# Moving waits, constants and filler products in a fused attention and mixture-of-experts layer

## What was changed

Five parts. TensorE multiplies a 128x128 tile of ones by itself 26 times before its first work and 3 times after the projections; for that the row of ones becomes a square. The cap tile is made later on GpSimd, and its semaphores are joined with others. The first group's bounds are written by GpSimd and ScalarE, one half each. TensorE's wait for the last rotation products moves from the end of the projections to the third score unit. ScalarE's shared high parts move from tiles 5 to 12 to tiles 8 to 15. At the end, ScalarE takes a tile's root before the scaling of the tile ahead of it, and VectorE scales the last tile.

```diff
...
     x_hi, x_lo, xs1 = overlay(nc, place["x_split"], ("x_hi", [P, KC, TOKENS], F32R), ("x_lo", [P, KC, TOKENS], F32R),
                               ("xs1", [P, KC, CHUNK], F32))
     xs = xs0, xs1
-    sum_heads, least, least_row, k_one, all_one, ones_row, less_one = overlay(
+    sum_heads, least, least_row, k_one, all_one, all_ones, less_one = overlay(
         nc, place["kept"], ("sum_heads", [P, 32], BF16), ("least", [P, CHUNKS], F32), ("least_row", [P, 1], F32), ("k_one", [1, 1], F32),
-        ("all_one", [1, 1], F32), ("ones_row", [1, P], F32), ("less_one", [P, 1], F32))
+        ("all_one", [1, 1], F32), ("all_ones", [P, P], F32), ("less_one", [P, 1], F32))
     with ExitStack() as until_built:
         acc = [until_built.enter_context(nc.psum_tensor(f"acc{s}", [P, 2, CHUNK], F32)) for s in range(N_SETS)]
         small = until_built.enter_context(nc.psum_tensor("small", [P, CHUNK], F32))
...
                 if s == 1 and n + 2 < CHUNKS:
                     split_x(n + 2)
+        act.wait_ge(top_done, 3)
+        act.wait_ge(k_blank, 2)
+        write_bound(lambda out, src: nc.scalar.activation(out, src, ACT.Copy), 0, 1)
+
     def vector(dve):
         tt = nc.vector.tensor_tensor
-        nc.vector.memset(ones_row[:], 1.0)
+        nc.vector.memset(all_ones[:], 1.0)
         nc.vector.memset(least_row[:], 0.0).then_inc(made, 1)
         def split_w(s):
...
         nc.vector.tensor_tensor(norm_lo[0:96], norm[0:96], norm_hi[0:96], ALU.subtract).then_inc(norm_low, 1)
     def gpsimd(pool):
-        make_cap(pool)
-
         nc.gpsimd.memset(sum_heads[:], 1.0).then_inc(made, 1)
         pool.wait_ge(made, 2)
         nc.gpsimd.affine_select(out=sum_heads[:], in_=sum_heads[:], compare_op=ALU.is_ge, fill=0.0, base=0,
...
         pool.wait_ge(made, 3)
         nc.gpsimd.affine_select(out=sum_heads[:], in_=sum_heads[:], compare_op=ALU.is_ge, fill=0.0, base=PAIRS - 1,
                                 pattern=[[PAIRS, 32]], channel_multiplier=-1).then_inc(made, 1)
+        make_cap(pool)
         def split_x(n):
...
         pool.wait_ge(projected, 3 * COLS)
         pool.wait_ge(v_kept, 2)
         stage_first(pool)
-        write_bound(pool, 0)
-
-    def write_bound(pool, p):
-
-
         pool.wait_ge(top_done, 3)
+        write_bound(nc.gpsimd.tensor_copy, 0, 0)
+        pool.wait_ge(bounded, 2)
+
+    def write_bound(copy, p, z):
+
+        rows = slice(64 * z + 32, 64 * z + 35)
+        copy(k_st[p][rows, :], bound[rows, 0:1].to_broadcast([3, SEQ])).then_inc(bounded, 1)
+
+    def write_bounds(pool):
+
         for z in range(2):
-            rows = slice(64 * z + 32, 64 * z + 35)
-            nc.gpsimd.tensor_copy(k_st[p][rows, :], bound[rows, 0:1].to_broadcast([3, SEQ])).then_inc(bounded, 1)
-            pool.wait_ge(bounded, 2 * p + z + 1)
+            write_bound(nc.gpsimd.tensor_copy, 1, z)
+            pool.wait_ge(bounded, 3 + z)
     def tensor(pe):
+        def keep_busy(times):
+            for _ in range(times):
+                nc.tensor.matmul(acc[0][:, 0, 0:P], all_ones[:], all_ones[:], start=True, stop=True)
+
         def norms(n, s):
             pe.wait_ge(squared, n * N_SETS + s + 1)
...
                     last = nc.tensor.transpose(v_ps[:, t * P + half * 64:t * P + half * 64 + 64], v_t[upper, half, t * P:(t + 1) * P],
                                                ident[upper, upper])
             last.then_inc(v_turned, 1)
+
+
+        pe.wait_ge(made, 3)
+        keep_busy(26)
         for n in range(CHUNKS):
             if n >= 1:
...
         norms(CHUNKS - 1, 2)
         pe.wait_ge(top_least, 4)
-        nc.tensor.matmul(v_ps[:, P:P + 1], ones_row[:], k_one[:], start=True, stop=True).then_inc(top_turned, 1)
+        nc.tensor.matmul(v_ps[:, P:P + 1], all_ones[0:1, :], k_one[:], start=True, stop=True).then_inc(top_turned, 1)
         pe.wait_ge(top_least, 6)
         nc.tensor.transpose(small[0:1, 0:P], least_row[:], ident[:]).then_inc(top_turned, 1)
-
-        pe.wait_ge(products, CHUNKS * N_SETS)
+        pe.wait_ge(products, LAST - 1)
+        keep_busy(3)
     all_stored = [(s, CHUNKS * SET_STORES * DMA) for s in stored] + [(norm_stored, CHUNKS * NORM_STORES * DMA)]
-    ended = dict(stored=all_stored, top=(top_done, 4), values=(v_kept, CHUNKS), last_parts=last_parts, write_bound=write_bound)
+    ended = dict(stored=all_stored, top=(top_done, 4), values=(v_kept, CHUNKS), last_parts=last_parts, write_bounds=write_bounds,
+                 products=(products, CHUNKS * N_SETS))
     return dict(sync=sync, scalar=scalar, gpsimd=gpsimd, vector=vector, tensor=tensor), ended
...
     LOADS, STAGES = 12, 2 * REP
     wo_in, gate_in, gate_made, wo_made, a_made = [sem(n) for n in ("wo_in", "gate_in", "gate_made", "wo_made", "a_made")]
     PIECES = 2 * 3
-    cap_made, k_blank, q_ones, bounded, v_blank = [sem(n) for n in ("cap_made", "k_blank", "q_ones", "bounded", "v_blank")]
+    constants, k_blank, q_ones, bounded = [sem(n) for n in ("constants", "k_blank", "q_ones", "bounded")]
     scored, expd, masked, weighed = sem("scored"), sem("expd"), sem("masked"), sem("weighed")
     v_staged, out_copied = sem("v_staged"), sem("out_copied")
...
                               ).then_inc(v_staged, 1)
     def make_cap(pool):
-        nc.gpsimd.memset(cap[:], LARGEST).then_inc(cap_made, 1)
-        pool.wait_ge(cap_made, 1)
+        nc.gpsimd.memset(cap[:], LARGEST).then_inc(constants, 1)
+        pool.wait_ge(constants, 1)
         nc.gpsimd.affine_select(out=cap[:], in_=cap[:], compare_op=ALU.is_ge, fill=0.0, base=0,
-                                pattern=[[1, P]], channel_multiplier=-1).then_inc(cap_made, 1)
-        pool.wait_ge(cap_made, 2)
+                                pattern=[[1, P]], channel_multiplier=-1).then_inc(constants, 1)
+        pool.wait_ge(constants, 2)
     def stage_first(pool):
         for p in range(2):
-            nc.gpsimd.memset(v_st[p][:, :, HEAD:VW], 1.0).then_inc(v_blank, 1)
-            pool.wait_ge(v_blank, p + 1)
+            nc.gpsimd.memset(v_st[p][:, :, HEAD:VW], 1.0).then_inc(constants, 1)
+            pool.wait_ge(constants, 3 + p)
             stage_v(p)
             pool.wait_ge(v_staged, p + 1)
-    def gpsimd(pool, values_kept, write_bound):
-        write_bound(pool, 1)
+    def gpsimd(pool, values_kept, write_bounds):
+        write_bounds(pool)
         pool.wait_ge(*values_kept)
         nc.gpsimd.memset(w_gate[:].bitcast(F32), 0.0).then_inc(gate_made, 1)
         pool.wait_ge(gate_made, 1)
...
                 dve.wait_ge(a_made, PIECES * pair + piece)
                 nc.vector.tensor_tensor(lo, o, hi, ALU.subtract).then_inc(a_made, 1)
-        dve.wait_ge(cap_made, 2)
+        dve.wait_ge(constants, 2)
         for g in range(GROUPS + 1):
             for beat in range(NB if g < GROUPS else 0):
                 if g >= 1 and beat == 2:
...
                     divide(g // 2 - 1, 2 * (beat - 4) + 1)
         copy_out(GROUPS - 1, 1)
-    def tensor(pe):
+    def tensor(pe, products):
         def score(n, parity, kt, half, j):
             a, b = span(kt, half)
             view = score_view(ring[n % 3], kt, half, j)
...
                         pe.wait_ge(bounded, 2 * (g + 1))
                 for i, (kt, half, j) in enumerate(units_of(beat)):
                     n = g * UNITS + 2 * beat + i
-                    if n >= 3:
+                    if n == 2:
+
+                        pe.wait_ge(*products)
+                    elif n >= 3:
                         pe.wait_ge(expd, n - 2)
                     score(n, g % 2, kt, half, j)
...
             sem(n) for n in ("x_turned", "x_kept", "e_gated", "e_silued", "e_acted", "act_turned", "act_kept", "e_downed", "y_kept")]
         late_turned, late_high, late_low = sem("late_turned"), sem("late_high"), sem("late_low")
         returned = [sem(f"returned{t}") for t in range(T)]
-        weighted, finished = sem("weighted"), sem("finished")
+        weighted, normed_last, finished = sem("weighted"), sem("normed_last"), sem("finished")
         block = c.enter_context(nc.Block())
...
             load_experts(2)
             for t in range(T):
-                sp.wait_ge(normed, T + t + 1)
+                sp.wait_ge(*((normed, T + t + 1) if t < T - 1 else (normed_last, 1)))
                 sp.dma_start(out[t * P:(t + 1) * P, :], rows[:, t, :]).then_inc(finished, DMA)
             sp.wait_ge(finished, T * DMA)
...
                 act.wait_ge(averaged, t + 1)
                 nc.scalar.activation(spread[:, t:t + 1], moments[:, t, 1:2], ACT.Sqrt, bias=eps[:, 0:1]).then_inc(rooted, 1)
                 norm(t, t + 1)
-                if 5 <= t < 5 + 2 * SHARED:
-                    shared_high((t - 5) // 2, (t - 5) % 2)
+                if 8 <= t < 8 + 2 * SHARED:
+                    shared_high((t - 8) // 2, (t - 8) % 2)
                 if t in (8, 12):
                     keep_logits(t // TILES - 2)
             keep_logits(2)
...
                     root_some(FIRST_ROWS, 12, T + 12)
```

(12 more changed lines are left out.)

## What the kernel has to compute

```python
xq, xk = rope(x @ Wq), rope(x @ Wk); xv = x @ Wv
probs = softmax(causal(xq @ xk.T / 4))
x = layernorm(x + (probs @ xv) @ Wo)
shared = (silu(x @ sg.T) * (x @ su.T)) @ shared_w_down.T
top-2 of softmax(x @ gate_w.T), renormed -> combine
moe = sum_e combine[:, e] * ((silu(x @ g_e.T) * (x @ u_e.T)) @ w_down_e.T)
return layernorm(x + moe + shared)
```

## The kernel as it stood

| what | value |
|---|---|
| median of 3 runs | 738.89 us (736.23 to 740.21) |
| profiled execution, its own time | 737.08 us |
| its span | 735.1 us |
| PE busy | 701.0 us, 95% |
| ACT, DVE, POOL busy | 59%, 57%, 23% |
| PE busy, clock: 90 to 95 us | 1.86 us, 0.91 |
| the same: 95 to 100 us | 1.95 us, 0.50 |
| the same: 100 to 110 us | 9.72 us, 0.78 |
| the same: 396 to 400 us | 2.94 us, 0.73 |
| the same: 400 to 404 us | 4.00 us, 0.84 |
| eight products of L1609 from 397.69 us | 3.15 us |
| the same from 414.94 and 427.20 us | 1.84 and 1.85 us |

### One profiled run, no edit

The page is one execution under the profiler, slowest core; times in us unless marked ns, Lnnn a source line. Parts: engine busy times, 40 slices in busy tenths (PEclk is TensorE's granted clock), DMA queues, the critical chain, the costliest instruction groups (busy, mean ns, idle before and its releaser), DMA issues.

```text
span 735.1 us, 12199 instructions
## 1 busy us (share of the span) xinstructions
PE 701.0 (95%) x4349; PEld 439.6 (60%) x4349; DVE 419.5 (57%) x771; ACT 435.3 (59%) x594; POOL 169.8 (23%) x174
## 2 busy tenths in 40 slices
PE   4999979999999999999998999998999999999994
PEld 3777623333333333333387888887777777778883
DVE  2899873464646455464665634663333333445895
ACT  3554469999999999999945643111222222332256
POOL 0536021111000000000009521144232233206730
PEclk9999979999999999999999999999999999999998
DMA  8145958675767576575358116019945545425673
GB/s 314 62 150 167 193 162 233 113 112 99 129 99 128 92 121 95 101 110 95 93 124 323 58 58 214 1 42 366 343 165 172 163 161 165 144 87 154 194 226 128
DMA packets 56492, 109.46 MB, mean 149 GB/s; under 512 B 11568, under 2 KB 21424, under 8 KB 56432
## 3 DMA queue, kind: packets, MB, share of 16 engines
q1 hardware_dynamic: 40736, 70.89, 40.3%
q0 software_dynamic: 7216, 23.86, 11.0%
q10 hardware_dynamic: 8480, 13.91, 5.0%
HBM read 72.19 MB, written 31.98 MB: 142 GB/s over the span
## 4 chain that ended last, share of the span: by engine, by line
PE 74%; ACT 8%; DMA 6%; issue 5%; DVE 5%; SPq 1%; POOL 1%; ACTq 0%; POOLq 0%; DVEq 0%
PE out_ps L916 13%; PE bank L1755 11%; PE ring L899 11%; PE acc L466 10%; PE bank L1626 9%; ACT prob L784 6%; PE bank L1765 6%; PE bank L1671 4%; PE bank L1586 3%; PE bank L1736 3%; DMA q_st<-m_scratch 1%; PE bank L1609 1%; DVE rows L1525 1%; DMA d_c<-r_scratch 1%; DMA s_dn<-in_w_down 1%
## 5 line engine op out<-in xcount | busy, mean ns | idle before, releaser
L784 ACT ACTIVATE prob<-ring 128x1024 f32<-128x1024 f32 (+1 forms) x320 | 266.3, 1032 | 5.9 <-PE ring L899 5.9
L916 PE MATMUL out_ps<-prob,v_st 128*32 128x512 f32 (+3 forms) x1536 | 157.8, 498 | 0.3 <-DVE prob L875 0.3
L899 PEld LDWEIGHTS ring<-q_st,k_st 64*128 64x128 f32 x768 | 66.9, 187 | 133.7 <-ACT prob L784 89.3
L875 DVE TENSOR_TENSOR prob<-prob,cap 128x256 f32<-128x256 f32 (+1 forms) x192 | 96.3, 515 | 71.9 <-ACT prob L784 70.2
L899 PE MATMUL ring<-q_st,k_st 64*128 64x512 f32 (+3 forms) x768 | 131.6, 411 | 5.6 <-issue 3.5
L1755 PE MATMUL bank<-w_all,x_t 128*128 x376 | 91.6, 386 | 0.1
L1302 ACT ACTIVATE gate<-bank 128x128 f32<-128x128 f32 x47 | 13.0, 277 | 101.8 <-PE bank L1755 101.8
L1755 PEld LDWEIGHTS bank<-w_all,x_t 128*128 128x128 f32 x376 | 67.7, 190 | 9.3 <-issue 0.3
L1148 POOL DMA_INDIRECT x_g<-x_scratch,table x47 | 44.6, 949 | 97.0 <-PE bank L1736 95.6
L1503 DVE TENSOR_TENSOR acts<-bank,gate 128x128 f32<-128x128 f32 x47 | 13.7, 292 | 77.7 <-ACT gate L1302 77.7
L916 PEld LDWEIGHTS out_ps<-prob,v_st 128*32 128x32 f32 x1536 | 33.5, 108 | 39.1 <-issue 28.1
(11 more groups left out here) (231 smaller groups left out, 1120.5 us busy)
## 6 DMA issues: line engine op xcount, KB each, us to landing
y_scratch<-y ACTq DMA_DIRECT2D x47, 256.0 KB, 2.5
q_scratch<-parts SPq DMA_DIRECT2D x32, 256.0 KB, 3.6
q_st<-q_scratch SPq DMA_DIRECT2D x32, 256.0 KB
w_all<-in_w_gate_up SPq DMA_DIRECT2D x16, 512.0 KB, 8.5
k_st<-k_scratch SPq DMA_DIRECT2D x96, 64.0 KB
q_st<-q_scratch SPq DMA_DIRECT2D x32, 128.0 KB
rows<-in_x SPq DMA_DIRECT2D x4, 1024.0 KB, 9.7
o_c<-o_t SPq DMA_DIRECT2D x64, 64.0 KB, 3.9
```

What stands on the lines that cost most here:

```text
L784: nc.scalar.activation(prob_view(kt, j, a, b), score_view(ring[n % 3], kt, half, j), ACT.Exp, scale=SCALE).then_inc(expd, 1)
L875: nc.vector.tensor_tensor(diag, diag, cap[:].unsqueeze(1).to_broadcast([P, heads, P]), ALU.min).then_inc(masked, 1)
L899: last = nc.tensor.matmul(view[:, 2 * z + jj if j is None else z, :], k_st[parity][rows, kt * P:(kt + 1) * P], q_st[parity][rows, jj, a:b] ...
L916: last = nc.tensor.matmul(out_ps[VW * h:VW * (h + 1), a:b], v_st[g % 2][:, kt, :], prob_of(kt)[:, h, a - first_of(kt):b - first_of(kt)], s ...
```

## Expected

TensorE, busy 95% of the span, was taken to set the pace, with gains only where it idles or runs at the lower clock: 0.6 + 1.1 + 0.8 + 1.0 = 3.5 us. Predicted 735.2 us, range 731.8 to 738.0.

## Timing with the edit

The edit saved 0.66% of the run time.

The changed kernel takes 732.88 us (median of 6 runs, 732.19 to 733.60) against 737.65 us (median of 6, 736.23 to 740.21) for the kernel before: ratio 0.9934, 95% interval 0.9919 to 0.9949, so 4.8 us faster.

What follows compares the result with a forecast made beforehand.

Steps and rivals of the forecast that it cites:

- I count 0.8 us net: Output projection: freeing ScalarE's late load saves 3.6 us, less a division wait of about 1.9 us and possible clock loss.
- The start: Before the first real product: products of ones raise the clock early, about eleven products some 0.2 us shorter each; gain 0.6 us.
- of 2.1 us only about 0.6 us remains: Start: the first sums of squares, at 21.45 us, still need ScalarE's square behind load-bound splits, which limits the gain.
- The hand-over: Projections to attention: without the wait for VectorE's last product, TensorE's flag test starts earlier, first score near 96.55 us; gain 1.1 us.
- The end: Last rows: the last root no longer stands behind a 0.81 us scaling, and VectorE takes the last row; gain 1.0 us.

## Looking back

### Why the forecast held in its range, and where its steps missed

The forecast was 735.2 us with a range of 731.8 to 738.0; 732.88 us lies inside, 2.3 us under the middle. About 1.2 us of that is the starting point: the kernel before came out at 737.65 us in the joint runs and not at 738.89. The sum of the forecast's steps was a gain of 3.5 us (which from 738.89 gives 735.4 and not 735.2), and 4.8 us was measured. The most likely outcome, at a chance of 0.50, was put at a change within 0.5%; it was 0.66%, by the interval 0.51 to 0.81%. That the steps' sum of 3.5 us lies near the 3.9 us of the two traces is luck: up to an early mark in attention 1.4 us less came than forecast, in the output projection 1.2 us more, at the end 0.2 us less, and 0.8 us came from a stretch that the forecast left out.

**Main cause.** The shared weights' high parts, moved three row tiles later on ScalarE, gave 2.0 us. With that move alone the kernel before went from 737.63 to 735.59 us, and with it undone the changed kernel went from 732.88 to 734.74 us. Before, ScalarE stood 4.60 us in front of a weight load that had not landed, and with it the scaling of the next row; TensorE waited 2.01 us for that row and then ran 3.4 us at 1.2 GHz.

The rest of the 4.8 us is only in part tied to a part of the change. With TensorE's wait for the last products put back 1.0 us was lost, with the first 26 products of ones taken out 0.15 us, with the old end nothing; with the 1.86 us of the high parts that is 3.0 us. The three products of ones behind the projections, the later cap tile and the bounds on two engines were never taken back alone, and no run shows where the other 1.8 us of the medians comes from.

**The step that missed most: "I count 0.8 us net" for the output projection.** It set against a loss of 3.6 us a new wait of about 1.9 us for GpSimd's divisions, and kept back another 0.9 us in case the clock fell again behind it. The new wait came as described, and was 1.66 us. But the clock stayed at 2.4 GHz behind it (12 products in 2.98 us, against 2.75 to 2.78 with no wait ahead), so the 0.9 us was not paid, and the net was 2.0 us. The mechanism was right; the term for the clock was sized wrongly. The new wait stands behind four elementwise passes on GpSimd of 1.3 us each. The Trainium skill, "Trainium Architecture — The Big Picture", section "The five engines, in one table", puts GpSimd at half of VectorE's pace for such work. The trace agrees: 1.29 us for 128x512 on GpSimd, 0.69 on VectorE.

**The start: a gain of 0.6 us was forecast, and it was a loss.** That TensorE would come only 0.5 us earlier to the sums of squares was right (20.92 against 21.45 us). What failed is "of 2.1 us only about 0.6 us remains": it took the early arrival as harmless. TensorE stood idle 1.60 us, and a stretch at 1.2 GHz followed that cost 1.6 us (12 products in 4.54 us instead of 2.96), so the projections ended 1.05 us later. With the idle time filled by eight more products of ones the clock stayed up and the first exponential came 1.03 us earlier; with the first 26 products taken out the slow stretch was gone too. Yet neither kernel was measurably faster (732.85 and 733.03 us against 732.88), so the start's loss is shown in the traces and not in the time. In both traces the low clock at the hand-over went on for 8.3 and 8.6 us behind the first score instead of 6.8, which goes with the 0.34 and 0.45 us that were lost by ScalarE's 41st exponential, 35 us into the attention. The kernel with the idle time filled still had 0.69 us there and 0.66 at the routing, but 0.25 at the last four rows, with a wait for gathered rows between them of 1.29 us against 1.12. Why the median shows nothing at all was not found.

**The hand-over: 1.1 us forecast, 1.24 us found.** With the wait for the last products put back the first score came 1.34 us later and the kernel took 733.88 us. The flag test is what the first score stood behind, in all eight traces: TensorE's load of the flag takes 0.58 to 1.12 us, and the first score comes 1.5 to 2.0 us behind the load's start and 0.2 us behind the end of the test's branch, when both bounds have been written for 0.8 us or more. Before, the load started 0.04 us behind the last product; in the changed kernel it starts 0.04 us behind VectorE's write of the flag. That the bounds are written by two engines was not tried alone. GpSimd took 2.13 us for both, so by an estimate from these rows one engine would have written them until 97.7 us, 0.2 us later than the first score starts now.

Start and hand-over together left 0.19 us at the first exponential and 0.34 us at the 41st, where 1.7 us was forecast. The start accounts for the 1.4 us missing: it lost 1.05 us instead of gaining 0.6.

**The end: 1.0 us forecast.** The last write moved by 1.26 us against VectorE's first addition into the first of the last four rows, and the span by 0.8 us; with the old end the kernel took 732.84 us, so no run shows it in a median. What was left out is the stores: the last two rows are now ready 0.2 us apart, their stores of 256 KB each move in one stretch of 1.51 us, where the last one moved alone in 0.83 before, and the end comes 2.9 us after the last write instead of 2.5. The Trainium skill, "DMA: Bandwidth & Descriptors", section "Anatomy of one DMA — SWDGE (gpsimd) path", gives a fixed cost of about 2.0 us to a transfer of that path, mostly its receipt. The output stores here go out on another queue, SyncE's, and their median from issue to landing is 2.0 us with the moving of 256 KB in it, so the fixed part is smaller in this trace, by an estimate 1.2 us (2.0 less 0.83).

**Not in the forecast: 0.79 us between the routing and the last four rows.** Of it 0.48 is a shorter wait of TensorE for the gathered rows (1.12 against 1.60 us). The six other kernels had waits from 1.1 to 1.4 us there. No part of the change acts on it, and its cause stays open.

What also stays open is why the runs of the kernel before lie 3.7 to 6.5 us apart and those of the changed kernel 1.4. The moved weights are not enough: with them alone the runs lay 3.8 us apart. The traced 3.9 us is therefore the account of two executions, and the 4.8 us that of the medians.

### What to carry to other kernels

When a load can be late, look at what stands behind it in the same engine's list: moving its first use past the next few urgent pieces gave 2.0 us, though it made a new wait, on a third engine. Filler products ahead of the first work can cost more than they give if TensorE is starved right after (1.05 us at the end of the projections here); look at what the first dependent piece waits for. A gain in front of a long stage is worth what is left at a mark inside that stage, not at its first instruction.

### What the runs showed of the hardware

The clock fell after short idle times, and not after all of them. It went to 1.2 GHz behind idle times of 1.60 us (start) and 2.01 us (output projection, before), with TensorE at work again by the time it fell; behind 1.66 us of idle time for GpSimd's divisions it stayed at 2.4 GHz, in the changed kernel and with the high parts moved alone. With the high parts put back it fell behind waits of 0.79 and 1.49 us. So the length of the gap alone did not decide.

At the hand-over the clock fell in every trace. Its low stretch was 6.8 us long in two of them (changed, high parts put back) and 10.2 us in six, but the time of the attention's first units goes with the part of it behind the first score. That part was 6.5 to 6.8 us in four traces (these two, the kernel before, and the kernel before with the high parts moved), and there ScalarE's 41st exponential came 34.5 to 34.7 us behind its first; it was 8.3 to 8.8 us in three (no first products of ones, idle time filled, wait for the last products put back), and there 34.9 to 35.1 us passed. With the old end it was 7.2 us, and 34.7 us passed. Two of these times have a wait taken off, 0.97 us with the high parts moved alone and 0.42 us with the old end, for a load of norms just ahead of the mark. So the first products of ones, when taken out, gave 0.53 us at the first exponential and 0.08 at the 41st.

TensorE's flag test is no small thing beside such gains: from the start of its load to the first score it took 1.5 us in the fastest trace and 2.0 us in the slowest, and the load alone 0.58 to 1.12 us.
